# Attention B with queries and keys projected transposed, moved through DRAM as two parts; unrolled ends; feed-forward residual and expert loads reordered

### What is the reference?

```python
qkv = x @ W_qkv + b_qkv                      # 16 heads of 16
scores = jnp.einsum('bihd,bjhd->bhij', q, k) / jnp.sqrt(jnp.float32(D_K))
scores = scores + jnp.transpose(rel_bias[rel], (2, 0, 1))[None]   # rel: clipped i - j
attn = jax.nn.softmax(scores, axis=-1)
out = jnp.einsum('bhij,bjhd->bihd', attn, v).reshape(B, S, D)
return out @ W_out + b_out
...
gates = jax.nn.sigmoid(xf @ Wg)              # 8 experts, the best 2 of each token
shared = jax.nn.silu(xf @ Ws1) * (xf @ Ws3) @ Ws2
h = jax.nn.silu(jnp.einsum('td,edf->tef', xf, We1)) * jnp.einsum('td,edf->tef', xf, We3)
out = (shared + routed) / (N_SHARED + TOP_K)
```

### Which lines change?

In attention B the queries and keys come out of the projection already transposed: the weight columns are the stationary operand and the normed rows the moving one. The bias is a column then. Both parts are stored to DRAM and loaded again, once in the keys' and once in the queries' arrangement; the 16 transposes of parts and their four copies are gone. The transposes of exponentials come six steps after their score product instead of five, and the value products two steps later. The first blocks' loads, and the bias tables', are reordered and split. The last eight blocks are unrolled, and no block past the last is projected. In the feed-forward layer the shared expert's residual is added half a step sooner, and a replaced expert is loaded in eight pieces, at most two under way.

```diff
         def run(eng, step):
             for k in range(BODY):
                 step(k, k)
-            with eng.Fori(1, N // BODY) as u:
+            with eng.Fori(1, N // BODY - 1) as u:
                 for k in range(BODY):
                     step(BODY * u + k, k)
+            for k in range(BODY):
+                step(N - BODY + k, k)
...
-        LAG = 5
-        PE_QK, PE_OUT, PE_XT, PE_WO, PE_OT, PE_V = 1, 3, 5, 6, 8, 10
-        PE_T = {10: 0, 12: 1, 13: 2, 15: 3}
-        PE_PV, ACT_O = 11, 12
-        ACT_OUT, ACT_XT = 2, 3
-        ACT_T = {9: 0, 12: 2, 14: 3}
-        DVE_STATS, DVE_QK, DVE_Y, DVE_O, DVE_V, DVE_T1 = 1, 3, 7, 8, 10, 13
+        PE_LAG, ACT_LAG, DVE_LAG = 6, 5, 6
+        PE_QK, PE_OUT, PE_WO, PE_XT, PE_V, PE_OT = (1, 3), 4, 7, 8, 11, 12
+        PE_PV, ACT_O = 13, 12
+        ACT_OUT, ACT_XT = 2, 7
+        DVE_STATS, DVE_QK, DVE_Y, DVE_V, DVE_O = 0, 4, 8, 12, 14
...
-            def move_q(j, k):
-                wait_apart(sp, t_by_act, 3 * j + 1)
-                wait_apart(sp, t_by_dve, j + 1)
-                wait_apart(sp, s_done, 16 * (j - 1))
-                at = k % IB * P
-                for lo in (0, 64):
-                    sp.dma_start(q_apart[lo:lo + 64, k % 2, lo // 64:HEADS:2, :].bitcast(F32),
-                                 q_T[lo:lo + 64, :, at:at + P].bitcast(F32)).then_inc(q_moved[k % 2], 16)
+            def store_parts(j, k):
+                wait(sp, hi_ready, j + 1)
+                wait(sp, lo_ready, j + 1)
+                for part in range(2):
+                    for half in range(2):
+                        sp.dma_start(hl_d[k % BODY, half, :, :, :, part, :].rearrange("n i d t -> (i d) n t"),
+                                     hl_T[half * 64:(half + 1) * 64, k % 4, part, :, :, :]
+                                     .rearrange("p m c t -> p (m c) t").bitcast(F32)).then_inc(hl_stored[k % 2], 16)
+            def load_k(j, k):
+                at = k % IB * P
+                wait_apart(sp, hl_stored[k % 2], 4 * own(j, k))
+                wait_apart(sp, k_moved[k % 2], 4 * own(j, k) - 64)
+                wait_apart(sp, s_done, 16 * (j - k % IB - IB))
+                for half in range(2):
+                    rows = hl_d[k % BODY, half, KD:2 * KD, :, :, :, :].rearrange("c i d b t -> (d b) (c i) t")
+                    for a in range(2):
+                        lo = half * 64 + a * 32
+                        sp.dma_start(k_T[lo:lo + 32, k // IB % 2, :, at:at + P].bitcast(F32), rows)\
+                            .then_inc(k_moved[k % 2], 16)
+            def load_q(j, k):
+                wait_apart(sp, s_done, 16 * (j - 1))
+                for half in range(2):
+                    for a in range(2):
+                        rows = hl_d[k % BODY, half, 0:KD, :, :, a, :].rearrange("c i d t -> d (c i) t")
+                        for b in range(2):
+                            lo = half * 64 + a * 32 + b
+                            sp.dma_start(q_apart[lo:lo + 32 - b:2, k % 2, half * 8:half * 8 + 8, :].bitcast(F32), rows)\
+                                .then_inc(q_moved[k % 2], 16)
...
+            load_x(0, 0)                     # then, in this order: bias columns, query and key weights,
...                                          # x 1, value weights, x 2, tables of heads 0 to 3 (512 columns), x 3, 4
+            store_parts(0, 0)
+            load_x(5, 5)
+            store_parts(1, 1)
+            load_k(0, 0)
+            sp.wait_ge(q_cleared, 1)
+            load_q(0, 0)
+            load_x(6, 6)
+            store_parts(2, 2)
+            load_k(1, 1)
+            store_parts(3, 3)
+            load_k(2, 2)
+            load_k(3, 3)
+            for h in range(4, HEADS, 2):
+                load_tables(h, False)
...
             def step(i, k):
-                if not isinstance(i, int) or i + 1 < N:
-                    move_q(i + 1, k + 1)
-                load_x(i + AHEAD + 3, k + AHEAD + 3)
+                if to_come(i, 1):
+                    load_q(i + 1, k + 1)
+                if to_come(i, AHEAD + 3):
+                    load_x(i + AHEAD + 3, k + AHEAD + 3)
+                if not has(i, 1):
+                    for h in range(0, HEADS, 2):
+                        load_tables(h, True)      # the other 384 columns
+                if to_come(i, AHEAD):
+                    store_parts(i + AHEAD, k + AHEAD)
+                    load_k(i + AHEAD, k + AHEAD)
...
-            def project_qk(j, k):
...
-                for c in range(KD):
-                    last = nc.tensor.matmul(QK(j), xn_T[:, k % 2, c, :], w_qkv[:, c, 0:2 * D],
-                                            start=c == 0, stop=c == KD - 1)
+            def project_qk(j, k, m):
...
+                for n in range(m * KD, (m + 1) * KD):
+                    for c in range(KD):
+                        last = nc.tensor.matmul(chunk(QK(j), n), w_qkv[:, c, n * P:(n + 1) * P], xn_T[:, k % 2, c, :],
+                                                start=c == 0, stop=c == KD - 1)
...
-            def transpose_parts(j, n):
...
             def scores(i, k, s):
...
-                    wait(pe, t_by_act, 3 * (i + IB))
-                    wait(pe, t_by_dve, i + IB)
+                    for p in range(2):
+                        wait(pe, k_moved[p], 32 * (i + IB))
                 if s == 0:
-                    wait(pe, q_moved[k % 2], ...)
+                    wait(pe, q_moved[k % 2], 8 * own(i, k))
...
             def replace_expert(e):                      # feed-forward
                 end = sp.value_load(ends_int[0:1, e - SLOTS:e - SLOTS + 1], min_val=0, max_val=SLOT_TILES)
                 wait_apart(sp, y_ps, end + STEPS)
-                load_expert(sp, e)
+                for n in range(PIECES):                 # 2 * KD + KF = 8
+                    if n > 1:
+                        sp.wait_ge(piece_loaded[n % 2], 16 * (PIECES // 2 * (e - SLOTS) + n // 2))
...
             for q in range(STEPS):
-                if q >= KF + LAG and q % KF == LAG:
-                    u = (q - LAG) // KF - 1
+                shared_hid(q)
+                if q + 1 >= KF + LAG and (q + 1) % KF == LAG:
+                    u = (q + 1 - LAG) // KF - 1
                     add_residual(GT * u)
                     add_residual(GT * u + 1)
-                shared_hid(q)
```

More of the change, by code:

```diff
@@ L773, in build_attention_b @@
         xn_T = sb("xn_T", [P, 2, KD, P])
-        qk = sb("qk", [P, 2 * D])
-        parts = sb("parts", [P, 2, HEADS, 4, DH])
-        q_T = sb("q_T", [P, HEADS // 2, SEQ], F32R)
+        qk_T = sb("qk_T", [P, 2, 2 * KD, P])
+        hl_T = sb("hl_T", [P, 4, 2, 2, KD, P], F32R)
         q_apart = sb("q_apart", [P, 2, HEADS, P], F32R)
@@ L810, in build_attention_b @@
         v_ps = sem("v_ps")
+        v_ready = sem("v_ready")
         qk_ready = sem("qk_ready")
-        v_ready = sem("v_ready")
         hi_ready = sem("hi_ready")
[L814 to L817, removed]
+        lo_ready = sem("lo_ready")
+        hl_stored = [sem(f"hl_stored{p}") for p in range(2)]
+        k_moved = [sem(f"k_moved{p}") for p in range(2)]
         q_cleared = sem("q_cleared")
@@ L872, in in_prologue, with chunk, place @@
             return isinstance(j, int) and j < AHEAD
[L874 to L892, removed]
+        def chunk(a, n):
+            return a[:, n * P:(n + 1) * P]
+        def place(h):
+            return h // 4 % 2 * 8 + h // 8 * 4 + h % 4
         def own(j, k):
             return 8 * (j - k % 2) + 16
+        skewed = ext_d[:, P - 1:P - 1 + P * (EXT - 1)].rearrange("h (p w) -> p h w", w=EXT - 1)
         @block.sync
@@ new lines, in _ @@
+            load_x(0, 0)
+            sp.dma_start(b_cols[:], b_qkv_d[0:2 * D].rearrange("(n p) -> p n", p=P),
+                         allow_slow_non_contiguous=True).then_inc(wqk_loaded, 16)
+            sp.dma_start(w_qkv[:, :, 0:2 * D], W_qkv[:, 0:2 * D].rearrange("(k p) n -> p k n", p=P))\
+                .then_inc(wqk_loaded, 16)
+            load_x(1, 1)
+            sp.dma_start(w_qkv[:, :, 2 * D:3 * D], W_qkv[:, 2 * D:3 * D].rearrange("(k p) n -> p k n", p=P))\
+                .then_inc(wv_loaded, 16)
@@ new lines, in _ @@
+            sp.dma_start(b_v[:], b_qkv_d[2 * D:3 * D].partition_broadcast(P)).then_inc(wv_loaded, 16)
+            load_x(2, 2)
+            load_tables(0, False)
+            load_tables(2, False)
+            load_x(3, 3)
+            load_x(4, 4)
+            store_parts(0, 0)
[7 more added lines that the diff above has]
+            load_k(1, 1)
@@ L999, in add_bias, with split @@
                 nc.gpsimd.tensor_tensor(x_p[:, k % 2, :], x_p[:, k % 2, :], b_o[:], ALU.add).then_inc(xb_ready, 1)
-            pool.wait_ge(w_loaded, 4 * 16)
             normalise(0, 0)
[L1003 to L1006, removed]
+            normalise(1, 1)
+            nc.gpsimd.memset(v_t[:].rearrange("p b i h w -> p (b i h) w")[:, :, DH:VW], 1.0).then_inc(v_ones, 1)
+            for j in range(2, AHEAD + 2):
```

(192 more changed lines are left out.)

94 lines of the change are left out of this document (37 added, 57 removed).

### What did one profiled run look like?

One profiled execution on the slowest core, in us unless ns is written; L12 is line 12 of the kernel. 1 busy time (PEld: TensorE's weight loads), 2 busy tenths in 40 slices (PEclk: granted clock), 3 DMA queues, 4 the chain that ended last, 5 costly groups with the idle time before them and its releaser, 6 DMA issues. The chain is left out here.

```text
span 2400.4 us, 63509 instructions
## 1 busy us (share of the span) xinstructions
PE 2235.5 (93%) x17580; PEld 1761.8 (73%) x17581; DVE 1655.8 (69%) x4290; ACT 1356.4 (57%) x3083; POOL 1227.2 (51%) x1539
## 2 busy tenths in 40 slices
PE   7999999879999999957999999998997999999997
PEld 4555555369988888835777777777775999888886
DVE  7999999766754444536888887887885676544443
ACT  5999999754233223315777777777774533222222
POOL 5788888551635556654333433433333243555564
PEclk9999999989999999988999999999998999999999
DMA  4777777653545443333111111111113354444432
GB/s 126 186 194 193 186 193 192 155 175 114 174 112 134 121 103 55 55 101 115 45 44 47 38 44 42 44 44 38 48 44 95 116 170 168 105 102 108 100 55 42
DMA packets 229027, 253.38 MB, mean 106 GB/s; under 512 B 24322, under 2 KB 195074, under 8 KB 224706
## 3 DMA queue, kind: packets, MB, share of 16 engines
q1 hardware_dynamic: 196770, 194.58, 28.2%
q0 software_dynamic: 27264, 37.46, 9.6%
q10 hardware_dynamic: 4800, 18.88, 2.1%
HBM read 134.62 MB, written 82.41 MB: 90 GB/s over the span
## 5 line engine op out<-in xcount | busy, mean ns | idle before, releaser
L2392 PE MATMUL f_bank<-f_ring,f_late_r 128*128 x1704 | 459.1, 405 | 3.5 <-issue 3.5
L1153 DVE CUSTOM_DVE_ANT_0 ab_e_t<-ab_s,ab_toep 128x512 f32<-128x512 f32 x512 | 346.9, 688 | 130.7 <-PE ab_s L1307 129.9
L1063 ACT ACTIVATE ab_e_t<-ab_e_t,ab_neg_max 128x512 f32<-128x512 f32 x512 | 363.3, 721 | 23.1 <-DVE ab_neg_max L1153 22.5
L435 ACT ACTIVATE aa_e_t<-aa_s,aa_neg_max 128x512 f32<-128x512 f32 x512 | 349.8, 708 | 32.7 <-DVE aa_neg_max L512 32.1
L512 DVE TENSOR_REDUCE aa_neg_max<-aa_s 128x1 f32<-128x512 f32 x512 | 333.2, 677 | 20.6 <-PE aa_s L640 18.6
L2392 PEld LDWEIGHTS f_bank<-f_ring,f_late_r 128*128 128x128 f32 x1704 | 301.3, 189 | 60.1 <-issue 6.5
L1315 PE MATMUL ab_et<-ab_ident_r,ab_e_t 128*128 128x128 f32 x2048 | 319.2, 279 | 21.6 <-DVE ab_e_T L1163 19.1
L989 POOL TENSOR_SCALAR ab_parts<-ab_qk 128x512 fp32r<-128x512 f32 x68 | 100.6, 1497 | 446.1 <-DVE ab_qk L1131 446.0
L1315 PEld LDWEIGHTS ab_et<-ab_ident_r,ab_e_t 128*128 128x128 f32 x2048 | 231.3, 141 | 91.7 <-ACT ab_e_t L1063 41.8
L1928 ACT ACTIVATE f_gate<-f_bank 128x512 f32<-128x512 f32 x142 | 84.9, 598 | 356.8 <-PE f_bank L2392 356.8
L2213 DVE TENSOR_TENSOR f_hid_T_low<-f_bank,f_hid_T_high 128x512 fp32r<-128x512 f32 x142 | 98.2, 691 | 261.6 <-ACT f_hid_T_high L1939 261.6
(11 more groups left out here) (249 smaller groups left out, 4687.8 us busy)
## 6 DMA issues: line engine op xcount, KB each, us to landing
f_ring<-experts_up SPq DMA_DIRECT2D x10, 2048.0 KB, 8.2
ab_q_apart<-ab_q_T SPq DMA_DIRECT2D x66, 256.0 KB, 3.9
aa_k_T<-aa_qk_T SPq DMA_DIRECT2D x128, 128.0 KB, 2.5
experts_up<-aa_w_split SPq DMA_DIRECT2D x32, 512.0 KB, 3.4
f_ring<-experts_up ACTq DMA_DIRECT2D x6, 2048.0 KB, 8.7
f_ring<-experts_down SPq DMA_DIRECT2D x10, 1024.0 KB, 11.0
token_rows<-f_xn_all SPq DMA_DIRECT2D x16, 518.0 KB, 9.2
aa_w_raw<-in_L_ffn_We SPq DMA_DIRECT2D x32, 256.0 KB, 2.7
```

The lines of the kernel that those rows point to most:

```text
L435: nc.scalar.activation(e_t[:, g, e, :], S[e][:], ACT.Exp, bias=shift, scale=-1.0, accum_out=den[:, g, e:e + 1]).then_inc(exp_done, 1)
L1063: nc.scalar.activation(e_t[:, q, :], e_t[:, q, :], ACT.Exp, bias=neg_max[:, q:q + 1], scale=-1.0)\
L1153: nc.vector.tensor_tensor_reduce(out=e_t[:, s % 8, :], in0=S[(k * 16 + s) % 3][:], in1=toep[:, s, at:at + SEQ], scale=1.0, scalar=3.0e38, ...
L2392: last = nc.tensor.matmul(bank[:], x_T_parts[x_part][:, p, k, :], ring[:, slot, up_weights(k, w_part, col)], start=x_part + w_part + k == ...
```

### How fast was the old version?

| | |
|---|---|
| time, median of 3 runs | 2405.22 us (2400.92 to 2405.32) |
| the profiled execution's own time | 2402.14 us |
| its span, first to last instruction | 2400.4 us |
| granted TensorE clock, mean | 0.973 |
| TensorE busy | 2235.5 us (93%) |
| VectorE busy | 1655.8 us (69%) |
| ScalarE busy | 1356.4 us (57%) |
| GpSimd busy | 1227.2 us (51%) |

### What happened to the run time?

The kernel now needs 3.5% less time.

The changed kernel takes 2317.49 us (median of 4 runs, 2314.0 to 2321.91) against 2403.07 us for the kernel before on the same chip: a ratio of 0.9646, 95% interval 0.9623 to 0.9669. The profiled execution's span is 2314.5 us, 85.9 us less than before.

A forecast was written before the change was run, and what follows sets the result against it. The prediction took TensorE, busy 97.41 of 100 us, to set the pace in attention B's steady part. Savings of 36 + 15 + 4 + 22 + 6 = 83 us gave 2322 us, range 2275 to 2370 us.

The forecast's parts named there:

- the last blocks: Attention B's last four blocks also lose their projections, another 2.5 us each or so: 4 x 3.8 = 15 us saved.
- the loop's jump: Attention B's loop: one fewer jump back saves the 3.8 us TensorE waits on issue there, 4 us in the sum.
- the feed-forward layers: Both feed-forward layers: smaller loads may take most of TensorE's 4.0 us wait for gathered rows, 6 us in all.
- the steady block: Attention B's steady blocks: TensorE sets the pace, so less TensorE work saves 1.3 us x 28 = 36 us.
- The price of 16 transposes: Attention B, each block: giving up 16 transposes of parts frees 36.3 / 18 = 2.0 us of TensorE.
- The price of the new projection: Attention B, each block: 16 instructions of 128 columns cost 2.5 us for 1.9 before, 0.6 us more.
- the start of attention B: Before the first score products: weights in two parts and tables later save some 22 of 65 us, despite the detour.
- The way to slower: Attention B: scores wait 5 us for queries through DRAM, 32 x 5 = 160 us, about 2480 us; slower has chance 0.07.

### Why was the prediction right in its sum and wrong in its two large terms?

The forecast was 2322 us (2275 to 2370); 2317.49 us was measured. It was a sum of five savings: the last blocks and the loop's jump came about as priced, the feed-forward layers gave some us more, and the two largest missed, by some 10 us and by 18 us, in opposite directions.

**Main cause.** Of the 85.9 us between the two profiled spans, 52.3 us come from the first 28 blocks of attention B, whose typical length fell from 21.95 to 19.95 us, and 16.0 us from the last four. The shorter block takes two things together: less work on TensorE, and a schedule (the lags, and the steps at which the side tasks stand) in which TensorE doesn't wait. The new projection in the whole schedule of before gave a block of 21.72 us (2359.82 us in all, 47 us above the changed kernel by the ratios to the kernel before), so alone the work removed was worth 0.23 us a block. With 16 transposes a block put back in the new schedule, and nothing else, the block was 21.28 us (2352.28 us in all, 36 us above), so with about the old work on TensorE, though without the four copies of the parts, the new schedule was worth 0.67 us. Both make 2.00 us, about twice their sum. Over all of the first 28 blocks, each time with one jump of the loop less, it is 15.3 us, 22.7 us and both together 52.3 us.

**The failed step: the steady block, forecast 36 us, measured 45 to 48 us.** That is the 52.3 us without the one jump back of the loop less, which was forecast apart at 4 us. It gave 3.9 us by TensorE's waits (7.9 us became 4.0 us) and 7.3 us by the lengths of the two blocks at that jump before (26.3 and 24.9 us, for 21.95 us each). The forecast read a TensorE busy 97.41 of 100 us as the pace-setter, and let nearly every us taken off it count. Three parts of that step failed:

- That the work could be taken out with nothing else moved. With the old schedule TensorE was busy 94.51 of 100 us, and waits for VectorE's copies of transposed exponentials, 19.9 us in 400 us for 10.8 us before, took the place of most of the work: of 0.85 us of busy time taken off a block, 0.62 us became idle time (97.41% of 21.95 us, 94.51% of 21.72 us). The likely reading is that a loop of TensorE, VectorE and ScalarE handing heads to each other was nearly as long as TensorE's work; the 2.6 us of idle time in 100 did not show that it stood so close.
- The price of 16 transposes: 2.0 us by the union of their busy time, 1.3 us by the run that put them back. A matmul's record is longer than its share of the engine, 252 ns in the mean for 83 ns of the block, and neighbours overlap. The Trainium skill, Perfetto Trace Analysis, section "Tensor Engine Instruction (MATMUL, LD_WEIGHTS)", says that the profiler estimates a TensorE instruction's end rather than observing it, so that its duration is a model; the run with the transposes put back agrees, with 2.05 us of busy time for 1.3 us of block.
- The schedule itself, which had no term in the sum. On top of the lighter projection it is worth 1.8 us a block (21.72 to 19.95 us); with the 16 transposes still there, 0.67 us (21.95 to 21.28 us). The price of the new projection, 2.5 us a block, was near: 2.15 us by busy time.

Numbers of a schedule go together. The two lags moved alone in the kernel before made it 61 us slower (2464.19 us; blocks of 23.7 us), and the two lags put back alone in the changed kernel made it about 128 us slower (2446.42 us; blocks of 24.7 us, with ScalarE waiting 2.7 us in each for a product that TensorE makes two steps later).

**The second miss: the start of attention B, forecast 22 us, measured 4.4 us.** Splitting and reordering the loads did bring the projections of the first four blocks to an end earlier: 38.6 us after the previous layer, for 55.6 us before with their transposes. Then TensorE waited 21.1 us for keys, for 8.2 us for queries before. What took the gain is the detour that the forecast named in half a sentence, "a store and two loads": four blocks need 16 stores, 16 key loads and 8 query loads, 0.53 to 0.65 us apart. With the key loads issued by a second engine the wait was 17.8 us and the time unchanged (2320.64 us), with the DMA engines 0.95 busy at 193 to 220 GB/s. The Trainium skill, DMA: Bandwidth & Descriptors, section "Issuing engines are not separate DMA queues", says that transfers from several issuing engines run on the same 16 DMA engines and that issuing on more of them saves only the time to initiate; here key loads that took 8.3 us to issue left SyncE's line and the wait fell by 3.3 us, which agrees. Whether the order of the line or the transfers cost more stays open: with either engine the third and fourth blocks' stores stood behind eight query loads, 5.15 us, that are needed no sooner than the keys. A second piece of the tables, left for later, then held VectorE for 6.3 us at the second block, which lasted 24.5 us.

**The terms that held.** The last four blocks, without projections, were forecast at 15 us and gave 16.0 (17.4 to 17.7 us a block but for the last; with the old schedule only 20.2 us, so the schedule is in this too). The feed-forward layers were forecast at 6 us. The traces differ by 6.1 us in the second layer and 8.5 us up to the end of the first, and undoing both edits gave back about 10 us by the ratios (2323.85 us): TensorE's waits of 2.7 to 3.0 us a layer for the residual, which had no term, and a part of its 4 us for gathered rows. That is 4 to 8 us more than forecast.

**The way to slower did not come.** It asked whether each block's scores would wait 5 us for the detour. After the first, 31 blocks waited 4.1 us in all, each time for the keys at the start of a sequence. The margin is small: from the projection of a sequence's last keys to their landing it takes 19 to 20 us, and a block lasts 20 us. The DMA engines are busy 0.38 of the steady stretch, for 0.17 before. They move 2.0 MB a block for 1.0 MB before, by GB/s and block length, which is double and not triple.

So the sum was right by luck, because errors cancelled: the blocks gained some 10 us more than forecast, since the schedule moved with the work, the feed-forward layers 4 to 8 us more, and the start 18 us less.

### What carries over to other kernels?

Where an engine is 97% busy and hands work around a loop of engines, work taken off it may turn into waiting, as most of it did here: look for the next loop's length, and move the lags and the places of the side tasks together, as one of them alone can cost more than the work was worth. Price an instruction on TensorE by what the stretch grows when it is added, not by its busy time. A detour through DRAM that costs little behind a block of other work is not free at the start, where nothing hides it: count its transfers there, one after another, and see which of them the next ones wait for.

### What did the runs show of the hardware?

- One more pass of 16 transposes of 128 columns costs TensorE 1.3 us, 0.08 us each, when the stream has no gap; in the kernel before the union of the records of 16 such transposes is 2.0 us, and of the added ones 2.05 us.
- A transfer of 64 KB in rows of 512 bytes took as long in SyncE's line as one of 128 KB: eight query loads in 5.15 us, four stores in 2.57 us. The first load of the layer, 128 KB in rows of 1 KB, took 0.33 us to issue.
- A jump back of the eight-block loop cost TensorE 3.3 to 4.8 us of waiting on issue, at each of the ten jumps in the eight traces (3.8 to 4.1 us in the kernels before and after), and the two blocks around it were 5.0 to 7.3 us longer than typical ones; entering the loop and leaving it cost no such wait.
